# First attention: the queries' squares summed on ScalarE, transposes in one run; smaller reorderings elsewhere

## The edit

In the first attention ScalarE sums the squares of each query head straight from PSUM, with four activations and their accumulated sums; the GpSimd squaring and the VectorE reduction go away, with one semaphore. TensorE transposes the next queries right behind the transposes of the probabilities, ahead of the query products. VectorE copies them out ahead of the softmax normalisation. Some upper and lower parts of weights move by a place or a step. Elsewhere instructions change only their order: in the key stage one key scaling and the copies of context sums, the evacuation of a few filler products, the entry of the second attention (residuals, query copy, upper parts of its output weights), and the entry of the last feed-forward part (layer norm parts, and when the last transposes run).

```diff
             def normalise(s, b):
                 pool.wait_ge(q_eps, s + 1)
...
                 pool.wait_ge(q_rstd, s + 1)
+                pool.wait_ge(q_out, s + 1)
                 q = heads4(q_raw[:, b % 2, :])
                 pool.tensor_tensor(q, q, over(sc0[:, 4, :], P), ALU.mult).then_inc(q_hat, 1)
 
-            square(0, 0)
             normalise(0, 0)
-            square(1, 1)
...
-                    if not (last and b >= 6):
-                        square(s + 2, b)
-                    for chunks, t, i, what, piece in l0_items(g, b, last):
-                        if chunks.pattern[i] == "P":
-                            low(pool, chunks, t, i, l0_dst(g, what, piece, 1), l0_dst(g, what, piece, 0))
+
+                    for bb in (b - 1, b):
+                        for chunks, t, i, what, piece in l0_items(g, bb, last):
+                            late = what == "o" or first and bb == 0
+                            if chunks.pattern[i] == "P" and late == (bb < b):
+                                low(pool, chunks, t, i, l0_dst(g, what, piece, 1), l0_dst(g, what, piece, 0))
...
             def q_evac(s, b):
+
                 act.wait_ge(q_mm, s + 1)
+                if not (isinstance(s, int) and s == 0):
+                    act.wait_ge(q_eps, s)
+                for h in range(GH):
+                    own = slice(h * P, (h + 1) * P)
+                    e = act.activation(q_sq[:, own], bank[:, 0, own], ACT.Square, accum_out=sc0[:, 7, h:h + 1])
+                e.then_inc(q_squared, 1)
...
                 act.activation(q_raw[:, b % 2, :], bank[:, 0, :], ACT.Copy).then_inc(q_out, 1)
...
                     e.then_inc(p_exp, 1)
+                    if b not in (1, 2) and not head:
+                        w_highs(g, b, items)
                     if not (last and b >= 6):
                         q_evac(s + 2, b)
...
-                    if b != 2:
+                    if b == 1 or head:
                         w_highs(g, b, items)
...
@@ second attention, ScalarE @@
                     pt1_evac(i, j, 1)
+                    if start:
+
+                        act.wait_ge(fill_mm, FILLS)
+                        o_highs(i, par)
                     normalised(i + j, 1 - j, 0)
                     if start:
                         fill_store(FILL_MAIN + 1)
-
-                        act.wait_ge(fill_mm, FILLS)
-                    if start or j == 0:
+                    if j == 0:
                         o_highs(i, par)
...
@@ first attention, VectorE @@
-            def q_sums(s):
+            def q_epsilon(s):
                 dve.wait_ge(q_squared, s + 1)
-                if not (isinstance(s, int) and s == 0):
-                    dve.wait_ge(q_eps, s)
-                dve.tensor_reduce(sc0[:, 7, :], heads4(q_sq[:, :]), AX.X, ALU.add).then_inc(q_sum, 1)
-                dve.wait_ge(q_sum, s + 1)
...
+                    if b == 2:
+                        q_epsilon(s + 2)
+                    if not (last and b == 7):
+                        qt_evac(s + 1)
                     dve.wait_ge(p_exp, s + 1)
...
                     dve.tensor_tensor(p0[:, :, :], p0[:, :, :], over(sc0[:, 0, :], P), ALU.mult).then_inc(p_norm, 1)
-                    if not (last and b == 7):
-                        qt_evac(s + 1)
+                    if b != 2 and not (last and b >= 6):
+                        q_epsilon(s + 2)
                     if not head:
                         ot_lo(s - 1, b + 1)
-                    if not (last and b >= 6):
-                        q_sums(s + 2)
...
@@ last layer norm, VectorE @@
             last_nmr(1)
+            last_out(5)
             ln_low(dve, 3, 0)
             ln_low(dve, 3, 1)
-            last_out(5)
...
             last_out(7)
+            last_nmr(3)
             ln_low(dve, 3, 4)
-            last_nmr(3)
...
@@ first attention, TensorE @@
                         pt(s - 1)
+
+                    entry = first and b in (1, 2)
+                    if not (entry or last and b == 7):
+                        q_transposes(s + 1, b + 1)
                     if not (last and b >= 6):
...
+                    if entry:
+                        q_transposes(s + 1, b + 1)
                     if not head:
                         pv(s - 1, b + 1)
-                    if not (last and b == 7):
-                        q_transposes(s + 1, b + 1)
...
@@ last feed-forward part, TensorE @@
+            def last_tiles(kt):
+
+                if kt >= 2:
+                    ln_transpose(pe, 3, 4 + kt)
...
-                    product(pe, bank[:, 2 * f + k, :], terms).then_inc(ab_mm, 1)
+                    product(pe, bank[:, 2 * f + k, :], terms, before=last_tiles if first and f == 0 and k == 1 else None).then_inc(ab_mm, 1)
...
-                    if first and f == 1:
-                        ln_transpose(pe, 3, 6)
-                        ln_transpose(pe, 3, 7)
```

More of the change, by code:

```diff
@@ L251, in two_layer_block @@
         ln2_eps, ln2_nmr, ln2_xnr, ln2_w, z_late = (sem("ln2_" + n) for n in ("eps2", "nmr2", "xnr", "w", "z_gated"))
-        (q_mm, q_out, q_squared, q_sum, q_eps, q_rstd, q_hat, qt_mm, qt_out, s_mm, s_masked, s_max, p_exp, p_inv, p_norm,
+        (q_mm, q_out, q_squared, q_eps, q_rstd, q_hat, qt_mm, qt_out, s_mm, s_masked, s_max, p_exp, p_inv, p_norm,
          pt_mm, pt_out, pt_low, v_high, v_staged, pv_mm, ot_high, ot_low, o_mm, x_added) = (
             sem("a0_" + n) for n in (
-                "q_mm", "q_out", "q_squared", "q_sum", "q_eps", "q_rstd", "q_hat", "qt_mm", "qt_out", "s_mm", "s_masked",
+                "q_mm", "q_out", "q_squared", "q_eps", "q_rstd", "q_hat", "qt_mm", "qt_out", "s_mm", "s_masked",
                 "s_max", "p_exp", "p_inv", "p_norm", "pt_mm", "pt_out", "pt_low", "v_high", "v_staged", "pv_mm", "ot_high", "ot_low", "o_mm", "x_added"))
@@ L541, in f0_free @@
                 eng.wait_ge(fill_mm, NB)
-        F0_EARLY = {3: (F0_X, F0_X + 1), 4: (F0_X + 2, F0_X + 3, F0_W), 5: (F0_W + 1, F0_W + 2, F0_W + 3), 6: (F0_R, F0_A, F0_A + 1)}
+        F0_EARLY = {2: (F0_X, F0_X + 1), 3: (F0_X + 2, F0_X + 3, F0_W), 4: (F0_W + 1, F0_W + 2, F0_W + 3), 5: (F0_R, F0_A), 6: (F0_A + 1,)}
         F0_TAIL = (F0_A + 2, F0_A + 3)
@@ L806, in _ @@
                             operand_low(pool, k)
-            def square(s, b):
-                pool.wait_ge(q_out, s + 1)
-                if not (isinstance(s, int) and s == 0):
-                    pool.wait_ge(q_sum, s)
-                pool.tensor_tensor(q_sq[:, :], q_raw[:, b % 2, :], q_raw[:, b % 2, :], ALU.mult).then_inc(q_squared, 1)
             def normalise(s, b):
@@ L831, in group @@
                         normalise(s + 1, b + 1)
-                    if not (last and b >= 6):
-                        square(s + 2, b)
-                    for chunks, t, i, what, piece in l0_items(g, b, last):
-                        if chunks.pattern[i] == "P":
-                            low(pool, chunks, t, i, l0_dst(g, what, piece, 1), l0_dst(g, what, piece, 0))
+                    for bb in (b - 1, b):
[3 more added lines that the diff above has]
+                                low(pool, chunks, t, i, l0_dst(g, what, piece, 1), l0_dst(g, what, piece, 0))
                     if last:
+                        for i in F0_EARLY.get(b - 1, ()):
+                            low(pool, f0_c, 0, i, f0_dst(i, 1), f0_dst(i, 0))
                         if b == 6:
                             ln_rstd(pool, 1, 0)
-                        for i in F0_EARLY.get(b, ()):
-                            low(pool, f0_c, 0, i, f0_dst(i, 1), f0_dst(i, 0))
             groups(pool, group)
@@ L1060, in _ @@
                             operand_high(k)
-                    if n == 0 and s in (2, 3):
-                        context_high(s + 3)
                     g = STEPS * n + s + RING
@@ L1067, in _ @@
                             operand_high(k)
+                    if n == 0 and s in (2, 3):
+                        context_high(s + 3)
                     if n == SUS - 1 and s == 2:
@@ L1176, in _ @@
             ln_high(act, 1, 7)
-            fill_evac(3)
             high0(F0_Y + 2)
             high0(F0_Y + 3)
+            fill_evac(3)
             r_evac(1)
@@ L1284, in _ @@
             q_diff_highs(0)
[L1285 to L1288, removed]
+            fill_evac(12)
+            residual(0)
+            residual(1)
+            fill_evac(13)
+            q_copy(0)
             fill_store(FILL_MAIN - 1)
-            q_copy(0)
-            for b in range(4, NB):
+            for b in range(2, NB):
                 residual(b)
@@ L1549, in hook @@
                     dve.tensor_scalar(sc0[:, 1, :], sc0[:, 0, :], EPS * P, None, ALU.add).then_inc(k_eps, 1)
-                i = k0_turn(n, slot, 6)
+                i = k0_turn(n, slot, 7 if n == 1 and slot < 8 else 6)
                 if i is not None:
@@ L1569, in hook @@
                         dve.wait_ge(op_low, STEPS * SUS)
-                        q_sums(0)
```

(9 more changed lines are left out.)

## The computation

```python
def rmsnorm(x, w):
    return x * rsqrt(mean(x * x, -1) + EPS) * w

# first attention (batch 8, 128 queries, 128 keys each, 32 heads of 128)
q = rmsnorm(heads(layernorm(x) @ Wq.T), q_norm_w)
k = rmsnorm(repeat(heads(ctx @ Wk.T), 4), k_norm_w)
v = repeat(heads(ctx @ Wv.T), 4)
x = x + heads_back(softmax(q @ k.T / sqrt(128) + mask) @ v) @ Wo.T
x = x + routed_ffn(layernorm(x))          # 64 experts of rank 8, top 16
x = x + attention_with_bias(layernorm(x)) # second attention
x = x + silu_ffn(layernorm(x))            # weights packed in 4 bits
```

## Where the time went without the edit

| what | value |
|---|---|
| time, median of 3 (lowest, highest) | 1680.8 us (1680.2, 1682.73) |
| profiled execution: own time, span | 1680.19 us, 1678.0 us |
| busy share of the span: PE, VectorE, ScalarE, GpSimd | 98%, 73%, 47%, 46% |
| TensorE busy in 375 to 890 us (first attention) | 510.22 of 515 us |
| TensorE busy in 950 to 1050 us (into the second attention) | 93.64 of 100 us |
| TensorE busy in 1590 to 1678 us (end) | 82.22 of 88 us |
| mean of one exponential, 128 x 128, on ScalarE (256 of them) | 391 ns |
| mean of one GpSimd squaring of the queries (64 of them) | 1114 ns |
| granted TensorE clock | 0.999 |

### Profiler output for the unedited kernel

The page is one execution under the profiler, slowest core; times in us unless marked ns, Lnnn a source line. Parts: engine busy times, 40 slices in busy tenths (PEclk is TensorE's granted clock), DMA queues, the critical chain, the costliest instruction groups (busy, mean ns, idle before and its releaser), DMA issues.

```text
span 1678.0 us, 27711 instructions
## 1 busy us (share of the span) xinstructions
PE 1642.6 (98%) x8424; PEld 1379.3 (82%) x8424; DVE 1229.0 (73%) x2225; ACT 794.8 (47%) x2118; POOL 769.5 (46%) x622
## 2 busy tenths in 40 slices
PE   7999999999999999999999999999999999999998
PEld 6788888887888888888888777888888888878886
DVE  6889667668778788788793576776767767687775
ACT  3333222425445544445455366666666666642221
POOL 4555444445455445454462384544555454322220
PEclk9999999999999999999999999999999999999999
DMA  4465555533102102112022243323232332323231
GB/s 139 156 199 193 191 194 163 151 113 107 62 15 75 44 31 69 44 38 69 13 76 70 69 129 105 120 99 117 98 130 105 119 116 85 123 77 113 88 100 51
DMA packets 121897, 169.98 MB, mean 101 GB/s; under 512 B 9440, under 2 KB 62944, under 8 KB 121824
## 3 DMA queue, kind: packets, MB, share of 16 engines
q1 hardware_dynamic: 112480, 164.66, 29.9%
q10 hardware_dynamic: 9344, 4.40, 0.9%
HBM read 124.99 MB, written 44.04 MB: 101 GB/s over the span
## 4 chain that ended last, share of the span: by engine, by line
PE 86%; DVE 5%; POOL 3%; issue 2%; ACT 1%; DMA 1%; SPq 0%; DVEq 0%; ACTq 0%; POOLq 0%
PE bank L325 24%; PE bank L327 24%; PE bank L326 23%; PE bank L353 5%; PE bank L2082 3%; PE bank L2337 3%; PE bank L2293 3%; DVE w_o L317 1%; POOL wop L453 1%; DMA raw<-l_k_dram 1%; DVE raw L1466 0%; DVE q_t L1508 0%; POOL w_v L317 0%; DVE sm L1524 0%; POOL ws L917 0%
## 5 line engine op out<-in xcount | busy, mean ns | idle before, releaser
L325 PE MATMUL bank<-w_o,o_t 128*128 128x512 f32 x512 | 211.7, 414 | 2.5 <-POOL w_o L317 2.0
L453 POOL TENSOR_TENSOR wop<-raw,wop 128x1024 fp32r<-128x1024 f32 x60 | 146.3, 2448 | 138.6 <-ACT wop L1000 138.6
L327 PE MATMUL bank<-w_o,o_t 128*128 128x512 f32 x512 | 201.9, 394 | 0.0
L326 PE MATMUL bank<-w_o,o_t 128*128 128x512 f32 x512 | 200.5, 392 | 0.0
L1244 ACT ACTIVATE p<-sm,nmx 128x128 f32<-128x128 f32 x256 | 99.8, 391 | 112.0 <-PE bank L353 57.8
L812 POOL TENSOR_TENSOR q_sq<-q_raw 128x512 f32<-128x512 f32 x64 | 71.3, 1114 | 164.7 <-ACT q_raw L1013 164.7
L1080 ACT ACTIVATE p_t<-bank 128x512 fp32r<-128x512 f32 x64 | 38.3, 599 | 200.5 <-PE bank L353 200.5
L1000 ACT ACTIVATE wop<-raw 128x1024 fp32r<-128x1024 f32 x62 | 64.7, 1058 | 130.2 <-PE bank L327 127.0
L325 PE MATMUL bank<-wop,cb 128*128 128x512 f32 x280 | 112.1, 400 | 11.6 <-DVE wop L1512 5.7
L926 POOL TENSOR_TENSOR bm<-m,b_sb 128x512 f32<-128x512 f32 x64 | 81.9, 1290 | 88.2 <-DMA b_sb<-bias_dram 56.9
L325 PE MATMUL bank<-cb,xn_t 128*128 (+1 forms) x288 | 118.7, 412 | 0.0
(11 more groups left out here) (270 smaller groups left out, 4750.3 us busy)
## 6 DMA issues: line engine op xcount, KB each, us to landing
v_d<-stg SPq DMA_DIRECT2D x64, 256.0 KB, 2.6
k_d<-stg SPq DMA_DIRECT2D x64, 256.0 KB, 2.2
raw<-l_q_dram SPq DMA_DIRECT2D x64, 256.0 KB, 2.9
raw<-l_o_dram SPq DMA_DIRECT2D x64, 256.0 KB, 3.4
k_t<-k_d SPq DMA_DIRECT2D x32, 512.0 KB, 4.6
v<-v_d SPq DMA_DIRECT2D x32, 512.0 KB, 3.2
raw<-l_k_dram SPq DMA_DIRECT2D x19, 512.0 KB, 4.3
pk<-f_p_dram SPq DMA_DIRECT2D x33, 256.0 KB, 3.4
```

The source lines that it names most:

```text
L325: pe.matmul(dst, lh, rh, start=(first and k == 0), stop=False)
L326: pe.matmul(dst, lh, rl, start=False, stop=False)
L327: last = pe.matmul(dst, ll, rh, start=False, stop=(final and k == n - 1))
L453: eng.tensor_tensor(wop[:, g % RING, 1], w_operand(g // STEPS, g % STEPS), wop[:, g % RING, 0].bitcast(F32), ALU.subtract).then_inc(op_low, 1)
```

## Measured

Faster: a run takes 1.3% less time than it did.

The changed kernel takes 1658.15 us (median of 4, 1657.36 to 1659.29) against 1680.5 us before: the ratio is 0.9866, with a 95% interval of 0.9851 to 0.9882. The profiled execution took 1657.69 us, with a span of 1655.9 us.

A forecast was written before the change was run, and what follows sets the result against it. TensorE was taken to bound the first attention with 8.00 us steps, so only its waits could be won: 2.3, 1.8, 1.2 and 2.5 us sum to 7.8 us, giving 1673 us, expected between 1665 and 1680.

The forecast's parts named there:

- One run of transposes instead of two: First attention: putting the eight transposes of a step in one run was said to save no TensorE time by itself.
- GpSimd's work out of VectorE's way: First attention: 64 squarings of 1.1 us leaving GpSimd, and reductions leaving VectorE, were said to be off the path.
- The wait for the copied queries: First attention: scores wait 3.3 us for copied queries; earlier transposes and copy were counted to win 2.3 us.
- The other places: Reorderings outside the first attention's query wait: 1.8 us, 1.2 us and 2.5 us were counted, 5.5 in all.
- The wait for the output weight at the second attention: Second attention: earlier upper parts of the output weights answer a 2.0 us wait, of which 1.8 us was counted.
- the last layer norm: Last layer norm: its new order answers a 1.6 us wait, of which 1.2 us was counted.
- Everything else: Small waits at the other places, together some ten microseconds of idle TensorE: 2.5 us was counted.
- The ring of query transposes, products, squares, power and scaling: First attention: new dependency loop up to the next transposes, 7.6 to 7.8 us, said to fit the 8.00 us step.
- the strongest case for a slower kernel: First attention: PSUM squares and hand-overs cost 0.6 us more, step 8.3 us, about 1694 us; chance of slower 0.12.

## Review

### Why the prediction was wrong

The kernel became 22.4 us faster, 1658.15 us, where 1673 us with at least 1665 was forecast. The direction was right; the terms of the sum were much too small, above all in the first attention: 2.3 us were counted there, and that part of the change alone made the kernel 13.2 us faster (1667.19 against 1680.37 us).

The main cause of the outcome is that TensorE's repeating step in the first attention became shorter, where the forecast took its 8.00 us as given but for one wait: from the first scores to the last it was 508.67 us before and 496.55 us after, 12.1 of the 22.1 us by which the span fell. The forecast read TensorE's busy 98% as work; a part of it was lost time, and 9.9 of the 22.1 us came out of it.

- **One run of transposes instead of two: 5.2 us, counted as nothing.** The step that failed was the sentence that eight transposes in one run save no TensorE time by themselves. With the query transposes alone put back behind the products with v, the step was 7.99 us instead of 7.90 and the kernel took 1663.3 us instead of 1658.15. In a step the 27 products took 6.40 us with two runs and 6.22 us with one; the transposes took 0.70 and 0.79 us.
- **GpSimd's work out of VectorE's way: about 6 us, counted as off the path.** The step that failed was that work which leaves GpSimd, itself half idle, can't matter. In the third step of each group (of eight steps) VectorE makes three lower parts of weights. They took 2.98 us before, while GpSimd first scaled and then squared, and 1.88 us when it did neither. The copy of the queries behind them came late, and two steps of the group took 0.50 and 0.21 us longer. With ScalarE squaring, and the new orders of transposes and query copy both undone, these long steps were gone and the first attention was 6.2 us shorter than before (502.51 against 508.67 us). With a useless GpSimd product of the same size added to that kernel they came back, at 0.33 and 0.09 us, and it took 1669.3 instead of 1663.75 us. So GpSimd beside VectorE is shown as the cause: a product of the squaring's size alone brings back 0.42 of the 0.71 us in each group. The traces put the other 0.29 us down to VectorE meeting GpSimd's scaling, which in the changed kernel runs at another time; no run tried that alone.
- **The wait for the copied queries: right to go, wrong in its cause and size.** The forecast put it down to the order of the copy behind the softmax normalisation and to the late transposes, and priced it at 2.3 us from the wait row. With the copy put back behind the normalisation the kernel took 1658.63 us, as the whole change; with the transposes put back as well, no step of a group waited. The order had nothing to do with it once GpSimd was out of the way. And the row tells only the gap between the bars: at the long steps before, it said 0.34 us where the step was 0.50 us longer, and the 0.21 us of the step behind are in no row.
- **The other places: 9.0 us, counted as 5.5.** The attention's part alone took 1667.19 us and the whole change 1658.15, a difference of 9.0 us. The wait for the output weight at the second attention, counted as 1.8 us, went with its 2.0 us and 1.6 us more, since TensorE's granted clock had been 0.50 behind it: its twelve products took 4.44 us before and 2.85 us after. (A new wait of 1.0 us came soon behind it.) At the last layer norm 1.2 us were counted; the one row fell by 0.5 us, all waits of that place from 2.9 to 1.8 us. Everything else was counted as 2.5 us together, and the reorderings of the key stage alone gave 3.1 us (the first scores began at 369.8 us, with the attention's part alone at 373.0).
- **The ring of query transposes, products, squares, power and scaling: did not bind.** It was put at 7.6 to 7.8 us against a step of 8.00, which was the strongest case for a slower kernel. It measured 6.93 us against 7.90. The term that was mis-sized is the squares: four of them from PSUM, with the reads of their sums, took 1.17 us, where 1.6 us and the reads had been taken from the exponentials; and the 3.41 us from transposes to the first read, with the 2.50 us from epsilon to the end of scaling, measured 3.38 and 2.38 us. That such a ring sets the step when it is too long is shown: with the one run of transposes alone and squares still on GpSimd, the kernel took 1760.88 us, most steps 8.5 to 9.2 us and one in each group 11.0 to 12.7 us.

What stays open is why the products of 512 columns come at 0.231 us behind two runs of transposes in a step and at 0.227 us behind one.

### What to carry to other kernels

Read a pipelined engine by the length of its repeating step and by the starts of its instructions, not by its busy share or by the gaps between bars: 9.9 of the 22.1 us saved here were booked as busy. A long wait of TensorE can cost more than its row, if the granted clock falls behind it (here 3.6 us for a row of 2.0, by the profiled executions). Before calling an engine's work off the path, look at what its neighbours do in the same microsecond: an instruction of VectorE with two SBUF inputs that takes 1.5 us beside a GpSimd instruction instead of 0.68 puts the GpSimd work on the path. When an operation is moved earlier in a software pipeline, add up the ring of operations that it closes; here the same reordering of transposes lost 80 us with the squares on GpSimd and won 5 us with them on ScalarE.

### What the runs showed of the hardware

- VectorE's lower parts of 128 x 512 with two SBUF inputs took 0.68 us with GpSimd quiet (all 24 after the change). Before it, the eight that began during a GpSimd squaring took 1.52 to 1.53 us and the seven that began during the end of the scaling 0.93 us; each ended some 0.55 us after the GpSimd instruction. The cast of 128 x 128, 0.22 us alone, took 1.02 us beside the scaling and ended within 0.1 us of it.
- ScalarE squared 128 x 128 out of PSUM in 0.28 us, one every 0.25 us with the read of the accumulator. An exponential of the same size out of SBUF took 0.39 us, one every 0.39 us.
- In a step with two runs of four transposes TensorE's fp32r products of 512 columns came every 0.231 us for ten of them behind each run. Behind one run of eight they came every 0.227 us from the third on, at the same granted clock of 1.00.
- TensorE's granted clock was 0.50 (1.2 GHz) behind waits of 1.96 us at the second attention and 2.89 us in a long step of the first; products then came every 0.43 us.
